# Half of a Fourier transform by copies, rotary angles on GpSimd, and weights read from PSUM in a four-block layer kernel

### Which function is being tuned?

```python
def autocorr(queries, keys, values, ...):          # queries = layernorm(x), keys = values = ctx
    q = (queries @ Wq.T + bq).reshape(B, L, H, dk)  # B 4, L 256, H 16, dk 8
    k = (keys @ Wk.T + bk).reshape(B, L, H, dk)
    v = (values @ Wv.T + bv).reshape(B, L, H, dk)
    qf, kf = rfft(q, axis=1), rfft(k, axis=1)
    corr = irfft(qf * conj(kf), n=L, axis=1).mean(axis=-1).transpose(0, 2, 1)
    weights, delays = top_k(corr, 5)
    w = softmax(weights, axis=-1)
    out = sum_i w[i] * roll(v, delays[i])           # per batch and head
    return out @ Wo.T + bo

def rope_cos_sin(position_ids):
    freqs = position_ids[:, :, None] * inv_freq     # 4 frequencies
    emb = concatenate((freqs, freqs), -1)
    return cos(emb), sin(emb)
...
x = x + tanh(g_xattn[0]) * autocorr(layernorm(x), ctx, ctx, ...)
x = x + tanh(g_ffn[0])   * product_key_experts(layernorm(x), ...)
x = x + tanh(g_xattn[1]) * rope_attention(layernorm(x), ctx, ..., x_pos, y_pos)
x = x + tanh(g_ffn[1])   * routed_experts(layernorm(x), ...)
```

### What does the change do?

ctx is multiplied by the first two column blocks only; the other two, which differ from them in one column, are made by copies on DVE (the second half of the constants, dft2, is loaded later, for wf alone). The angles move from DVE to POOL, with 27 instructions there. The root of the first layer norm is taken by ACT's square root, with one refinement step on DVE, in place of three steps from a bit pattern. Most fills move from DVE to POOL; the fill of kq stays on DVE and comes after the layer norm. Loads are grouped and ordered anew, and ctx's second group of transposes comes after the query products. wf stays in PSUM, where DVE reads it; before, ACT copied it to SBUF.

```diff
 groups = [
-    ["ctx", "dft"], ["x", "wkv0T", "wq0T", "rows", "ident", "ones"],
-    ["idft", "wo0T", "gates", "gamma", "beta", "pos", "bo", "tri", "io9", "io16", "Wkv1", "bv1"],
+    ["dft", "ctx"], ["wkv0T", "x"],
+    ["gates", "pos", "idft", "dft2", "wo0T", "gamma", "beta", "bo", "tri", "io9", "io16", "Wkv1", "bv1"],
...
+    ["rows", "wq0T", "ident", "ones"],
 ]
...
-            for g, names in enumerate(groups):
+            for g in (0, 1, 6, 2, 3, 4, 5):
...
-        wf = over(Glow, [P, 3, B * H])
+        wf = ps[:, 5, 128:320].rearrange("p (a c) -> p a c", a=3)
# GpSimd
+            g.memset(V[:, :, :], 1.0)
+            g.memset(ah[:, :], 1.0)
+            g.wait_ge(sem("warm_done"), 1)
+            g.memset(qk[:, :, :, DK:HW], 0.0).then_inc(sem("consts"), 1)
+            loaded(g, 6)
...
+            loaded(g, 2)
+            link(g.tensor_copy(posf[:, :], ld["pos"][:, :]))
+            A0, A1, A2 = ang[:, 0, :], ang[:, 1, :], ang[:, 2, :]
+            kk = eid[:, 0, 0, :]
...
+            for f in range(4):
+                i = g.tensor_scalar(A2.rearrange("p (t f) -> p t f", f=4)[:, :, f], posf[:, :], inv[f], None, ALU.mult)
+            link(i)
+            k = sm[:, :]
+            for dst, turn, shift in ((A0, 0.25, TWO_PI / 4), (A1, 0.0, 0.0)):
+                link(g.tensor_scalar(k, A2, 1.0 / TWO_PI, turn, ALU.mult, ALU.add))
+                link(g.tensor_scalar(k, k, ROUND, None, ALU.add))
+                link(g.tensor_scalar(k, k, ROUND, None, ALU.subtract))
+                link(g.tensor_scalar(dst, k, -C1, None, ALU.mult))
+                link(g.tensor_tensor(dst, dst, A2, ALU.add))
+                for c in (C2, C3):
+                    link(g.tensor_scalar(kk, k, -c, None, ALU.mult))
+                    link(g.tensor_tensor(dst, kk, dst, ALU.add))
+                link(g.tensor_scalar(dst, dst, shift, None, ALU.add))
+                i = g.tensor_scalar(dst, dst, 3.1415925, -3.1415925, ALU.min, ALU.max)
...
+            i.then_inc(sem("ang_ready"), 1)
# ScalarE
-            act.activation(scr[:, :], nhalf[:, 0:1], ACT.Tanh).then_inc(sem("scr_used"), 1)
-            loaded(act, 1)
+            act.activation(scr[:, :], nhalf[:, 0:1], ACT.Sqrt, scale=0.0).then_inc(sem("scr_used"), 1)
             for b in range(B):
                 act.wait_ge(sem("cf_psum"), b + 1)
-                copy(cf[:, b, :], ps[:, b, :], "cf_ready")
+                copy(cf[:, b, 0:2 * P], ps[:, CF_BANK[b], 0:256], "cf_ready")
+            act.wait_ge(sem("ln0_var"), 1)
+            act.activation(rs[:, 1, :], rs[:, 0, :], ACT.Sqrt).then_inc(sem("ln0_root"), 1)
             loaded(act, 2)
             act.activation(tg[:, 0:4], ld["gates"][:, :], ACT.Tanh).then_inc(sem("tg_ready"), 1)
...
             for k in range(2):
                 act.wait_ge(sem("xnf_psum"), k + 1)
                 copy(xnf[:, k, :], ps[:, 4 + k, :], "xnf_ready")
+            act.wait_ge(sem("q_psum"), 2)
+            copy(qf[:, 1, :], ps[:, 5, :], "qf_ready")
             for k in range(2):
                 act.wait_ge(sem("ctxT_psum"), k + 1)
                 copy(ctxT[:, 512 * k:512 * k + 512], ps[:, 7 - k, :], "ctxT_ready")
-            act.wait_ge(sem("q_psum"), 2)
-            copy(qf[:, 1, :], ps[:, 5, :], "qf_ready")
...
-            act.wait_ge(sem("wf_psum"), 1)
-            copy(wf[:, :, :].rearrange("p a c -> p (a c)"), ps[:, 4, 0:192], "wf_ready")
# VectorE
             v.memset(xnb[:, :], 1.0)
-            v.memset(V[:, :, :], 1.0)
-            v.memset(ah[:, :], 1.0)
-            v.memset(qk[:, :, :, DK:HW], 0.0)
-            v.memset(kq[:, :, :, DK + 1:HW], 0.0)
-            v.memset(kq[:, :, :, DK:DK + 1], 1.0).then_inc(sem("consts"), 1)
-            v.wait_ge(sem("consts"), 1)
+            v.memset(cf[:, :, VS * P:VS * P + 1], 0.0).then_inc(sem("xn_clear"), 1)
+            for h in range(2):
+                r = slice(2 * h, 2 * h + 2)
+                f = cf[:, r, 0:2 * P]
+                v.wait_ge(sem("cf_ready"), 2 * h + 2)
+                v.tensor_copy(cf[:, r, VS * P + 1:VS * P + P], f[:, :, P + 1:2 * P])
+                v.tensor_copy(cf[:, r, VCN * P + 1:VCN * P + P], f[:, :, 1:P])
+                v.tensor_copy(cf[:, r, VCN * P:VCN * P + 1], f[:, :, P:P + 1]).then_inc(sem("cfv_ready"), 1)
+            v.wait_ge(sem("xn_clear"), 1)
             loaded(v, 1)
-            layer_norm(xn, cur, NT, "xn0_ready")
-            loaded(v, 2)
...
+            rsqrt_act(rs, mv[:, :, 1], NT, "ln0_var", "ln0_root")
+            for t in range(NT):
+                v.tensor_scalar(xn[:, t, 0:D], cur[:, t, :], mv[:, t, 0:1], rs[:, 1, t:t + 1],
+                                ALU.subtract, ALU.mult).then_inc(sem("xn0_ready"), 1)
+            for r in (slice(DK + 1, HW), slice(DK, DK + 1)):
+                i = v.memset(kq[:, :, :, r], 1.0 if r.start == DK else 0.0)
+            i.then_inc(sem("kq_clear"), 1)
...
-            v.wait_ge(sem("wf_ready"), 1)
+            v.wait_ge(sem("wf_psum"), 1)
# TensorE
             for b in range(B):
                 for k in range(2):
-                    i = mm(ps[:, b, :], ctxs[:, 2 * b + k, :], dft[:, k, :, :].rearrange("p a c -> p (a c)"), k == 0, k == 1)
+                    i = mm(ps[:, CF_BANK[b], 0:256], ctxs[:, 2 * b + k, :],
+                           dft[:, k, :, :].rearrange("p a c -> p (a c)"), k == 0, k == 1)
                 i.then_inc(sem("cf_psum"), 1)
             loaded(pe, 1)
-            for bk, var_, w in ((0, VC, 0), (3, VC, 128), (1, VS, 0), (2, VCN, 0), (6, VSN, 128)):
+            for bk, var_, w in ((0, VC, 0), (3, VC, 128), (6, VSN, 128), (1, VS, 0), (2, VCN, 0)):
...
-            pe.wait_ge(sem("xn0_ready"), 1)
             for b in range(B):
+                pe.wait_ge(sem("xn0_ready"), 2 * b + 2)
...
             ctx_turned(0)
-            pe.wait_ge(sem("kv_ready"), 2)
-            ctx_turned(1)
-            pe.wait_ge(sem("xnf_ready"), 2)
             for k in range(2):
                 for b in range(B):
+                    pe.wait_ge(sem("xnf_ready"), 2 if b == 2 else 1)
                     i = mm(ps[:, 4 + k, b * P:b * P + P], ...
                 i.then_inc(sem("q_psum"), 1)
+            pe.wait_ge(sem("kv_ready"), 1)
+            ctx_turned(1)
...
-            for s, var_ in enumerate((VC, VS, VCN)):
+            for s, w in enumerate((dft[:, :, 0, :], dft2[:, :, 0, :], dft2[:, :, 1, :])):
                 for k in range(2):
-                    i = mm(ps[:, 4, s * 64:s * 64 + 64], dft[:, k, var_, :], wcT[:, k, :], k == 0, k == 1)
+                    i = mm(wf[:, s, :], w[:, k, :], wcT[:, k, :], k == 0, k == 1)
             i.then_inc(sem("wf_psum"), 1)
...
-            pe.wait_ge(sem("wf_ready"), 1)
# constants
-    dft = np.stack([c, sn, s, cn], 1)
+    dft, dft2 = np.stack([c, sn], 1), np.stack([s, cn], 1)
```

More of the change, by code:

```diff
@@ L195, in program @@
                 ld[name] = over(Ghigh, shape)
-            elif name in ("dft", "idft", "ctx", "wkv0T", "wq0T", "wo0T"):
+            elif name in ("dft", "dft2", "idft", "ctx", "wkv0T", "wq0T", "wo0T"):
                 ld[name] = over(Glow, shape)
@@ L302, in program @@
         assert all(v <= n for v, n in ((taken[id(Glow)], 4096), (taken[id(Ghigh)], 4096), (taken[id(Xb)], 4096), (taken[id(Sb)], 5888)))
+        CF_BANK = [4, 5, 1, 2]
         CW_BANK = [0, 1, 4, 5, 6, 7]
@@ L347, in _ @@
         def _(sp):
-            for g, names in enumerate(groups):
-                for n in names:
+            for g in (0, 1, 6, 2, 3, 4, 5):
+                for n in groups[g]:
                     if n == "dn":
@@ L372, in _ @@
                    allow_small_or_imprecise_dtypes=True).then_inc(sem("iox_ready"), 1)
-            loaded(g, 1)
+            g.memset(V[:, :, :], 1.0)
[3 more added lines that the diff above has]
+            loaded(g, 6)
             g.wait_ge(sem("dc_clear"), 1)
-            g.wait_ge(sem("warm_done"), 1)
             g.tensor_scalar(dc[0:1, 0:3, :].rearrange("p a c -> p (a c)"), ld["rows"][0:1, 0:384], float(L), None,
@@ L378, in _, with link @@
             g.tensor_copy(dc[0:1, 3, :], ld["rows"][0:1, 384:512]).then_inc(sem("dc_ready"), 1)
+            loaded(g, 2)
+            n = [0]
+            def link(ins):
+                ins.then_inc(sem("pool_chain"), 1)
+                n[0] += 1
+                g.wait_ge(sem("pool_chain"), n[0])
+            link(g.tensor_copy(posf[:, :], ld["pos"][:, :]))
+            A0, A1, A2 = ang[:, 0, :], ang[:, 1, :], ang[:, 2, :]
+            kk = eid[:, 0, 0, :]
+            inv = [float(x) for x in (np.float32(1.0) / np.float32(10000.0) ** (np.arange(0, DK, 2, dtype=np.float32) / np.float32(DK)))]
+            for f in range(4):
[13 more added lines that the diff above has]
+                i = g.tensor_scalar(dst, dst, 3.1415925, -3.1415925, ALU.min, ALU.max)
+                if turn:
+                    link(i)
+            i.then_inc(sem("ang_ready"), 1)
             g.wait_ge(sem("wc_ready"), 1)
-            loaded(g, 2)
             loaded(g, 3)
```

(70 more changed lines are left out.)

### Where does the old version spend its time?

One profiled execution on the slowest core, in us unless ns is written; L12 is line 12 of the kernel. 1 busy time (PEld: TensorE's weight loads), 2 busy tenths in 40 slices (PEclk: granted clock), 3 DMA queues, 4 the chain that ended last, 5 costly groups with the idle time before them and its releaser, 6 DMA issues.

```text
span 429.3 us, 8264 instructions
## 1 busy us (share of the span) xinstructions
PE 367.3 (86%) x2944; PEld 290.5 (68%) x2944; DVE 322.7 (75%) x1247; ACT 201.3 (47%) x401; POOL 113.8 (27%) x221
## 2 busy tenths in 40 slices
PE   8977699973785767785999998898999999999996
PEld 3865575433784646464777787786878887687996
DVE  7997853999999999979699888889723772253554
ACT  2353532481001102532757754482785589835521
POOL 2000020304536300655251359533033500010000
PEclk9999998996558869699799999999999999999999
DMA  6970000013000000000000000000000000000000
GB/s 225 348 273 0 2 1 2 2 20 152 2 3 0 2 1 2 2 1 2 0 2 3 2 2 2 2 2 13 2 2 2 2 1 15 2 0 2 12 2 12
DMA packets 6005, 11.92 MB, mean 28 GB/s; under 512 B 1997, under 2 KB 4557, under 8 KB 5454
## 3 DMA queue, kind: packets, MB, share of 16 engines
q1 hardware_dynamic: 5966, 11.42, 7.6%
HBM read 10.89 MB, written 0.52 MB: 27 GB/s over the span
## 4 chain that ended last, share of the span: by engine, by line
PE 44%; DVE 16%; POOL 4%; issue 2%; ACT 2%; DVEq 0%
PE ps L1220 41%; DVE mx L1124 4%; DVE Xb L1059 3%; POOL Sb L454 1%; PE ps L1527 1%; ACT probs L674 1%; PE ps L1470 1%; DVE HDb L1083 1%; DVE tix L960 1%; POOL rs L462 1%; DVE Y L1051 0%; PE ps L1549 0%; DVE Xb L1080 0%; DVE xnb L1184 0%; DVE top L953 0%
## 5 line engine op out<-in xcount | busy, mean ns | idle before, releaser
L1220 PE MATMUL ps<-dnb,Sb 128*128 128x128 f32 x448 | 56.1, 278 | 4.8 <-POOL Sb L454 3.1
L1220 PEld LDWEIGHTS ps<-dnb,Sb 128*128 128x128 f32 x448 | 53.3, 192 | 9.2 <-POOL Sb L454 3.8
L1220 PE MATMUL ps<-Y,Xb 128*128 128x32 f16 (+1 forms) x640 | 47.0, 240 | 12.8 <-DVE Xb L1059 9.1
L1220 PEld LDWEIGHTS ps<-Y,Xb 128*128 128x128 f16 x640 | 44.2, 167 | 19.2 <-DVE Xb L1059 12.3
L585 ACT ACT_TABLE_LOAD x37 | 47.5, 1283 | 0.7
L492 ACT ACTIVATE Sb<-ps 128x256 f32<-128x256 f32 (+2 forms) x54 | 26.5, 494 | 42.0 <-PE ps L1220 23.9
L717 ACT ACTIVATE Sb<-ps 128x256 f32<-128x256 f32 x84 | 31.1, 380 | 28.8 <-PE ps L1220 28.7
L1220 PE MATMUL ps<-ctxTb,sb_guT 128*128 128x256 f32 x168 | 44.1, 399 | 0.6 <-ACT ctxTb L492 0.6
L1124 DVE TENSOR_REDUCE mx<-ps 128x8 f32<-128x2048 f32 x16 | 36.6, 2288 | 7.1 <-PE ps L1220 7.1
L1220 PE MATMUL ps<-Xb,sb_guT 128*128 128x256 f32 x168 | 40.9, 383 | 0.0
L1059 DVE TENSOR_TENSOR Xb<-sb_downT,iox 128x2048 f16<-128x2048 f16 x32 | 40.3, 1279 | 0.8 <-PE ps L1220 0.6
(11 more groups left out here) (279 smaller groups left out, 677.4 us busy)
## 6 DMA issues: line engine op xcount, KB each, us to landing
sb_guT<-in_guT SPq DMA_DIRECT2D x1, 2688.0 KB
dnb<-in_dn SPq DMA_DIRECT2D x1, 1792.0 KB
simb<-in_w_q SPq DMA_DIRECT2D x1, 1024.0 KB, 7.0
simb<-in_w_qT SPq DMA_DIRECT2D x1, 1024.0 KB, 7.3
Gb<-in_ctx SPq DMA_DIRECT2D x1, 512.0 KB, 3.5
Gb<-in_dft SPq DMA_DIRECT2D x1, 512.0 KB, 4.3
sb_x<-in_x SPq DMA_DIRECT2D x1, 512.0 KB
sb_downT<-in_downT SPq DMA_DIRECT2D x1, 512.0 KB, 10.1
```

The lines of the kernel that those rows point to most:

```text
L1220: return pe.matmul(o, l, r, start=start, stop=stop)
```

### How fast was the old version?

| | before |
|---|---|
| time, median of 3 (lowest, highest) | 432.87 us (432.44, 433.41) |
| span of the profiled execution | 429.3 us |
| PE busy | 367.3 us (86%) |
| DVE busy | 322.7 us (75%) |
| ACT busy | 201.3 us (47%) |
| POOL busy | 113.8 us (27%) |
| chain that ended last, by engine | PE 44%, DVE 16%, POOL 4%, issue 2%, ACT 2% |

### What was expected?

Until the second block's layer norm, a chain with few independent branches, two stretches bounded by DVE's order. Savings of 1.1 + 2.3 = 3.4 us, 3.2 kept, lead from 432.87 to 429.7 us, range 428.5 to 431.4.

### What happened to the run time?

The edit saved 0.84% of the run time.

The changed kernel takes 429.15 us, the median of 14 runs (427.41 to 433.32), beside 433.14 us for the kernel before, the median of 14 runs (429.58 to 437.86). The ratio is 0.9916, with a 95% interval of 0.9891 to 0.9941: between 2.6 and 4.7 us less. Runs of either kernel spread over 6 to 8 us, so where the time went is read from the traces at fixed points of the work, and the times only confirm it.

A forecast was written before the change was run, and what follows sets the result against it.

The forecast's parts named there:

- the first stretch: Context transform to the spectra's product, bounded by DVE's order: about 1.3 us less there, 1.1 counted in the total.
- the wait for wf: DVE's idle 2.50 us before wf's copy by ACT: read from PSUM, DVE starts near 35.2, saving 2.3 us.
- kept up to the layer norm: After wf, DVE and PE run nearly without gaps to the second block's layer norm, so the 2.3 us should stay.
- The sum: DVE's balance at the spectra's product: 4.4 of angles, minus 2.7 for kq's fills and 0.4 for copies, leaves about 1.3 us.
- The transform: Context transform of 7.13 us: half the columns take about 3.6; key and value products start some 3 us earlier.
- The angles on POOL: 27 small instructions before the first key rotation, some 0.4 us each: 11 us in all, from about 12.8 to 24.
- the table loads: Two table loads of ACT between the angles and the first key rotation: just fit, may cost 0.2 us.
- The way to a slower kernel: POOL at 0.65 us per instruction: angles end near 30.5, first rotation 5.3 us later, about 435.5 us; slower given 0.06.

### Why was the prediction right, and which of its terms were off?

The forecast was 429.7 us, within 428.5 to 431.4, from 432.87; measured were 429.15 beside 433.14 us, a ratio of 0.9916 (0.9891 to 0.9941). The main cause is one wait, and the removal of that wait is most of the gain: 2.48 of the 3.20 us by which the second block's statistics came earlier. In the kernel before, PE finished wf, the transform of the softmax weights, at 35.08 us, but the copy of wf to SBUF, 0.34 us long, stood in ACT's order behind the copy of values that PE makes only after wf; it began at 37.23, and DVE stood idle for 2.50 us. With wf read from PSUM the idle time is gone. With that copy put back alone the idle 2.50 us came back and the kernel took 432.97 us, a ratio of 1.0003 (0.9963 to 1.0043) to the kernel before, although all the rest of the change stood. With the copy put back earlier in ACT's order the idle time was 0.37 us and the ratio 0.9927 (0.9889 to 0.9964). The kernel before with wf alone left in PSUM showed 0.9959 (0.9929 to 0.9989). That the forecast came so close is in part luck: the first stretch was taken 0.4 us too large and the wait for wf 0.2 too small, and runs of one kernel lie 6 to 8 us apart.

- **wf, forecast 2.3 us.** From the first key rotation to the first product with wf it was 8.91 us before (28.69 to 37.60) and 6.43 after (28.01 to 34.44): 2.48 us. The forecast that this would be kept up to the layer norm held: 3.16 us at that product, 3.20 at the statistics. That ACT kept to its order is what the rows of the late copy show: wf was ready at 35.08, yet ACT stood idle until 36.48 for the values ahead of it (3.01 us in all), made two copies, and began that of wf at 37.23. The Trainium skill's page "PSUM — Partial Sum Buffer", section "Engine vs sequencer instructions", states that ScalarE's queue is a strict first in, first out. The trace agrees, with these rows.
- **The first stretch, forecast 1.3 us, of which 1.1 kept; mis-sized.** It measured 0.61 us at the adds to the spectra, 0.92 at the first product of the spectra, for which 1.3 had been forecast (23.57 before, 22.65 after), and 0.68 at the first rotation. The sum took 4.4 us of angles off DVE and put 2.7 us of fills and 0.4 of copies on. One term was put at nothing: the fill starts only after an idle gap of 0.56 us, the same that it had before, where it hid in DVE's wait for data. The layer norm ended 0.52 us later (16.27 beside 15.75), for which 0.4 had been set aside; its last step took 2.27 us beside POOL's angles, 2.14 before, and 2.14 again with the angles back on DVE. Between the adds and the first product 0.3 us came back, most of it 0.23 us by which DVE no longer waited for PE. Then DVE's products took a little longer while POOL worked: 5.36 us from the first product to the first rotation, beside 5.12 before and 5.12 with the angles back on DVE.
- **The transform, forecast 3.6 us for half the columns.** It took 4.03, and the key and value products began 3.29 us earlier, as forecast (some 3). That DVE and not PE would decide what follows held as well: with the angles put back on DVE the first rotation came 3.72 us later, at 31.73, in spite of the shorter transform.
- **The angles on POOL, forecast 11 us from 12.8 to 24.** They ran from 12.17 to 24.24 us, 0.45 us for each of 27 instructions. ACT had the first values ready for the rotation more than a microsecond before DVE came to it, so the 0.2 us that the forecast set aside for the table loads was not spent. With the fill of kq moved out of DVE's way, this branch became the limit: DVE waited 1.46 us for ACT's copy of values, which stands behind the angles and a table load of 1.28 us, and the rotation gained 0.43 us of the 3.19 that DVE had saved.
- **The way to a slower kernel**, 0.65 us for each of POOL's instructions, did not come about: two of the 27 were that long, 0.69 and 1.04 us, both beside instructions of DVE with two inputs in SBUF. The time named for it, 435.5 us, does not follow from its own terms: 432.87 + 5.3 - 2.3 is 435.9.

What stays open is what the rest of the change is worth by itself. At the first rotation the traces show 0.68 us, 0.92 with wf copied as before, and 0.55 with wf copied earlier in ACT's order, all beside the one trace of the kernel before; with only wf changed, nothing of the first stretch, the rotation came 0.33 us later than there. As times, the ratio of 1.0003 with wf copied as before has an interval of 0.8% in all, over 3 us, and cannot tell 0.7 us from nothing. What wf is worth as a time is known as loosely: 1.8 us (0.5 to 3.1) in the kernel before. The square root on ACT and the new order of the loads were not tried by themselves. That the clock took 1.5 us back in the one execution with a profile is argued from its rows at either level, and no run isolated it.

### What carries over to other kernels?

Where an engine is idle behind a short copy, look at what stands ahead of that copy in its engine's order before counting its duration: 0.34 us of copying cost 2.50 us because of its place, and another order gave back 2.13 of them, no copy at all the whole. A PSUM result that an engine reads a few times may be read in place; here each of DVE's products took 0.41 to 0.42 us that way, and 0.42 to 0.43 from SBUF. When work is moved off a busy engine, ask in the same sum what comes into the place that it leaves: here 2.75 us of fill that had been hidden, and an idle gap of 0.56 us ahead of it, came into the place of 4.4 us of angles.

### What did the runs show of the hardware that had not been expected?

POOL's and DVE's instructions lengthened each other. A product of 128x64 on POOL took 0.32 us as a rule, and 1.04 us where it began at 21.06 us during an instruction of DVE with two inputs in SBUF (20.62 to 21.92). With the fill moved to the start of DVE's order, POOL's scaling of 128x64 took 1.23 us beside that same instruction of DVE, 0.69 beside the products of the spectra, and 0.37 where DVE read one input from PSUM. DVE's first product of the spectra took 0.85 us beside POOL's, and 0.69 without. The Trainium skill's page "SBUF — State Buffer", section "Who interferes with whom", states that a DVE instruction with two SBUF inputs contends with a GpSimd instruction that reads SBUF; the trace agrees, with the numbers above.

PE's granted clock also fell at different points in executions of much the same work. In the kernel with only wf left in PSUM, PE stood idle for 2.61 us before the correlation, and then ran at 0.50 of the full clock from 30 to 35 us. In the kernel before, it stood idle for 2.60 us at the same place, and in the changed kernel for 3.35, and the clock stayed at 1.00 in both.
